# Decoder layer on eight cores: absolute values taken from the unscaled rows, one output step placed later, and the gate product of group 1 drained in two halves

### What does this kernel compute?

```python
def _fp8(x):
    return x.astype(jnp.float8_e4m3fn).astype(jnp.float32)

def _reorder_quantize_x(x, idx):
    scale = jnp.max(jnp.abs(x)) / GLOBAL_DIV
    xr = (x / scale)[:, idx]
    scale_x = jnp.max(jnp.abs(xr), axis=1, keepdims=True) / FP8_MAX
    qx = _fp8(xr / scale_x)
    return (qx, scale_x, scale)

def _qlinear(qx, scale_x, scale, W, idx, out_idx=None):
    Wr = W[:, idx]
    w_scale = jnp.max(jnp.abs(Wr), axis=1, keepdims=True) / FP8_MAX
    qw = _fp8(Wr / w_scale)
    y = qx * scale_x @ (qw * w_scale).T * scale
    ...

qx, sx, sc = _reorder_quantize_x(xf, up_reorder_index)
g = _qlinear(qx, sx, sc, w_gate, up_reorder_index, out_idx=down_reorder_index)
u = _qlinear(qx, sx, sc, w_up, up_reorder_index, out_idx=down_reorder_index)
t = jax.nn.silu(g) * u
qt, st, sct = _reorder_quantize_x(t, down_reorder_index)
y = _qlinear(qt, st, sct, w_down, down_reorder_index)
...
x = x + _L0_attn_ref(_layernorm(x, axis=-1), ...)
x = x + _L0_xattn_ref(_layernorm(x, axis=-1), ctx_512, ...)
x = x + _L0_ffn_ref(_layernorm(x, axis=-1), ...)
```

### Which lines change?

In `y` and `tq` ScalarE takes plain absolute values, and waits for the rows alone and no longer for the factor; the factor moves into VectorE's lift, which becomes a multiply with a per-row factor followed by a maximum. The centred rows in `nrm` of the third norm no longer wait for `rstd`; the row scales `sx` and `st` are computed behind the rounding sum. In group 1 the gate product is drained in two halves, the first on a semaphore of its own (`gate_half`). In ORDER, `D` of (1, 0) stands behind `tq` of (1, 1).

```diff
--- before.py
+++ after.py
@@ -128,8 +128,8 @@
     (1, ('V', 'c', 1, 0)), (1, ('S', 'c', 1, 1)), (1, ('qT', 0)), (0, ('D', 0)), (1, ('V', 'c', 1, 1)),
     (0, ('tT', 1)), (1, ('G', 0)), (1, ('U', 0)), (1, ('h', 0)), (1, ('OT', 'c', 1, 0)), (1, ('Y', 'c', 1, 0)),
     (1, ('ln', 3, 1)), (0, ('D', 1)), (1, ('hk', 0)), (1, ('nrm', 3, 1)), (1, ('tq', 0)), (1, ('y', 1)),
-    (1, ('tT', 0)), (1, ('qT', 1)), (1, ('G', 1)), (1, ('U', 1)), (1, ('h', 1)), (1, ('hk', 1)), (1, ('D', 0)),
-    (1, ('tq', 1)), (1, ('tT', 1)), (1, ('D', 1)),
+    (1, ('tT', 0)), (1, ('qT', 1)), (1, ('G', 1)), (1, ('U', 1)), (1, ('h', 1)), (1, ('hk', 1)), (1, ('tq', 1)),
+    (1, ('D', 0)), (1, ('tT', 1)), (1, ('D', 1)),
 )
 
 NARROW_TILES = ("xT", "qk", "v", "mT", "OT", "Y", "ctxT", "xq", "xk", "xv", "qT", "tT", "D", "turn rows",
@@ -327,6 +327,7 @@
         th_rdy, w_rdy, t_rdy = sem("th_rdy"), sem("w_rdy"), sem("t_rdy")
         out_mul, out_rdy = sem("out_mul"), [sem(f"out_rdy{b}") for b in range(G)]
         v_self = sem("dve_step")
+        gate_half = sem("gate_half_full")
         stood = sem("stood")
 
         def wait_at(eng, semaphore, g, per_group, k):
@@ -775,6 +776,8 @@
                         for c in range(CD):
                             ins = pe.matmul(ps[0:T, h, 0:FH], qT[:, c, :], w[:, c, h * FH:(h + 1) * FH],
                                             start=(c == 0), stop=(c == CD - 1))
+                        if h == 0 and what == "G" and (g, unit[1]) in FAST:
+                            ins.then_inc(gate_half, 1)
                     ins.then_inc(done, 1)
                 elif what == "tT":
                     wait(pe, claim(at, *unit))
@@ -911,10 +914,10 @@
                 elif what == "y":
 
                     b = unit[1]
-                    wait_at(act, yk_rdy, g, G, b + 1)
+                    wait_at(act, xn_rdy[3], g, G, b + 1)
                     if g or b:
                         act.wait_ge(q_rdy, job_at[(g, ("y", b - 1)) if b else (g - 1, ("y", G - 1))])
-                    act.activation(yM, XN[3][:, b, :], ACT.Abs, scale=kMy[:, b:b + 1]).then_inc(abs_rdy, 1)
+                    act.activation(yM, XN[3][:, b, :], ACT.Abs).then_inc(abs_rdy, 1)
                 elif what == "qT":
                     wait(act, filled(at, *unit))
                     act.activation(qT.rearrange("p c t -> p (c t)"), tile(at, *unit)[:].bitcast(F16)[:, 0, 0:CD * T],
@@ -925,15 +928,15 @@
                     act.activation(th, gs, ACT.Tanh, scale=0.5).then_inc(th_rdy, 1)
                 elif what == "tq":
 
-                    b = unit[1]
-                    wait_at(act, tk_rdy, g, G, b + 1)
-                    act.activation(tM, us, ACT.Abs, scale=kMt[:, b:b + 1]).then_inc(abs_rdy, 1)
+                    wait_at(act, t_rdy, g, G, unit[1] + 1)
+                    act.activation(tM, us, ACT.Abs).then_inc(abs_rdy, 1)
                 elif what == "D" and (g, unit[1]) not in FAST:
 
                     b = unit[1]
                     wait(act, filled(at, *unit))
                     if b == 0:
                         wait_at(act, out_st, g, 16 * G, 0)
+                    wait_at(act, tk_rdy, g, G, b + 1)
                     act.activation(OUT[:, b, :], tile(at, *unit)[0:T, 0, 0:D], ACT.Copy,
                                    scale=st_[:, b:b + 1]).then_inc(free_sem(at, *unit), 1)
                 elif what == "tT":
@@ -1127,10 +1130,11 @@
                 dve.wait_ge(hi_rdy, hi_at[at] + 1)
                 dve.tensor_tensor(out, src, hi, ALU.subtract).then_inc(free_sem(at, *unit), 1)
 
-            def round_rows(g, job, x, k, m, s):
-
-                dve.wait_ge(abs_rdy, job)
-                step(dve.tensor_scalar(m, m, SUB, None, ALU.max))
+            def round_rows(g, at, x, k, kM, m, s):
+
+                settled(g)
+                dve.wait_ge(abs_rdy, job_at[at])
+                step(dve.tensor_scalar(m, m, kM, SUB, ALU.mult, ALU.max))
                 settled(g)
                 dve.scalar_tensor_tensor(out=s, in0=x, scalar=k, in1=m, op0=ALU.mult, op1=ALU.add).then_inc(qs_rdy, 1)
 
@@ -1186,8 +1190,8 @@
                     n = unit[1]
                     x = (X1, X2, X3)[n - 1][i]
                     parts = range(G) if n == 1 else unit[2:]
-                    wait_at(dve, ln_rstd[n], g, *((1, 1) if n == 1 else (G, unit[2] + 1)))
                     if n < 3:
+                        wait_at(dve, ln_rstd[n], g, *((1, 1) if n == 1 else (G, unit[2] + 1)))
                         for b in parts:
                             ins = dve.tensor_scalar(XN[n][:, b, :], x[:, b, :], mv[n][:, b, 0:1], rstd[n][:, b:b + 1],
                                                     ALU.subtract, ALU.mult)
@@ -1196,17 +1200,16 @@
 
                         b = unit[2]
                         c = slice(b, b + 1)
-                        step(dve.scalar_tensor_tensor(out=XN[3][:, b, :], in0=x[:, b, :], scalar=mv[3][:, b, 0:1],
-                                                      in1=mask_u[0:T, :], op0=ALU.subtract, op1=ALU.mult))
                         settled(g)
+                        dve.scalar_tensor_tensor(out=XN[3][:, b, :], in0=x[:, b, :], scalar=mv[3][:, b, 0:1],
+                                                 in1=mask_u[0:T, :], op0=ALU.subtract, op1=ALU.mult).then_inc(xn_rdy[3], 1)
+                        wait_at(dve, xn_rdy[3], g, G, b + 1)
                         step(dve.tensor_reduce(ry[:, c], XN[3][:, b, :], AX.X, ALU.max, apply_absolute_value=True))
                         settled(g)
                         step(dve.reciprocal(rry[:, c], ry[:, c]))
                         settled(g)
+                        step(dve.tensor_scalar(kMy[:, c], rry[:, c], FP8_MAX * 2.0 ** 20, None, ALU.mult))
                         step(dve.tensor_scalar(ky[:, c], rry[:, c], FP8_MAX, None, ALU.mult))
-                        step(dve.scalar_tensor_tensor(out=sx[:, c], in0=ry[:, c], scalar=1.0 / FP8_MAX, in1=rstd[3][:, c],
-                                                      op0=ALU.mult, op1=ALU.mult))
-                        dve.tensor_scalar(kMy[:, c], rry[:, c], FP8_MAX * 2.0 ** 20, None, ALU.mult).then_inc(yk_rdy, 1)
                 elif what == "xT" and unit[1] == 1:
                     hi, lo = (xT1[k][:].rearrange("p c n -> p (c n)") for k in range(2))
                     lo_of(at, unit, lo, ps[:, 0, 0:CD * N], hi)
@@ -1302,17 +1305,33 @@
                     stand(dve)
                 elif what == "y":
                     b = unit[1]
-                    round_rows(g, job_at[at], XN[3][:, b, :], ky[:, b:b + 1], yM, yS)
+                    c = slice(b, b + 1)
+                    round_rows(g, at, XN[3][:, b, :], ky[:, c], kMy[:, c], yM, yS)
+                    wait_at(dve, ln_rstd[3], g, G, b + 1)
+                    dve.scalar_tensor_tensor(out=sx[:, c], in0=ry[:, c], scalar=1.0 / FP8_MAX, in1=rstd[3][:, c],
+                                             op0=ALU.mult, op1=ALU.mult).then_inc(yk_rdy, 1)
                     if (g, b) in FAST:
                         dve.wait_ge(qs_rdy, job_at[at])
                         dve.tensor_tensor(yq[:, b, :], yS, yM, ALU.subtract).then_inc(q_rdy, 1)
                 elif what == "G":
 
                     b = unit[1]
-                    wait(dve, filled(at, *unit))
-                    dve.scalar_tensor_tensor(out=gs.rearrange("p (k n) -> p k n", k=2), in0=ps[0:T, :, 0:FH],
-                                             scalar=sx[:, b:b + 1], in1=sgu_bc[0:T, 0].rearrange("p (k n) -> p k n", k=2),
-                                             op0=ALU.mult, op1=ALU.mult).then_inc(free_sem(at, *unit), 1)
+                    wait_at(dve, yk_rdy, g, G, b + 1)
+                    if (g, b) in FAST:
+                        for h in range(2):
+                            if h == 0:
+                                dve.wait_ge(gate_half, FAST.index((g, b)) + 1)
+                            else:
+                                wait(dve, filled(at, *unit))
+                            cols = slice(h * FH, (h + 1) * FH)
+                            ins = dve.scalar_tensor_tensor(out=gs[:, cols], in0=ps[0:T, h, 0:FH], scalar=sx[:, b:b + 1],
+                                                           in1=sgu_bc[0:T, 0, cols], op0=ALU.mult, op1=ALU.mult)
+                        ins.then_inc(free_sem(at, *unit), 1)
+                    else:
+                        wait(dve, filled(at, *unit))
+                        dve.scalar_tensor_tensor(out=gs.rearrange("p (k n) -> p k n", k=2), in0=ps[0:T, :, 0:FH],
+                                                 scalar=sx[:, b:b + 1], in1=sgu_bc[0:T, 0].rearrange("p (k n) -> p k n", k=2),
+                                                 op0=ALU.mult, op1=ALU.mult).then_inc(free_sem(at, *unit), 1)
                 elif what == "U":
                     wait(dve, filled(at, *unit))
                     if g == 0 and unit[1] == 0:
@@ -1337,19 +1356,21 @@
                     settled(g)
```

(10 more changed lines are left out.)

### What does the profiler show before the change?

One profiled execution on the slowest core, in us unless ns is written; L12 is line 12 of the kernel. 1 busy time (PEld: TensorE's weight loads), 2 busy tenths in 40 slices (PEclk: granted clock), 3 DMA queues, 4 the chain that ended last, 5 costly groups with the idle time before them and its releaser, 6 DMA issues.

```text
span 249.2 us, 4563 instructions; the slowest of 8 cores (244.9 to 249.2 us)
## 1 busy us (share of the span) xinstructions
PE 209.0 (84%) x1668; PEld 160.9 (65%) x1668; DVE 165.4 (66%) x372; ACT 84.3 (34%) x165; POOL 97.3 (39%) x119
## 2 busy tenths in 40 slices
PE   7469596989999989999979999999999998760703
PEld 2145254567677978779767989878787786640401
DVE  5685779699977656638558843504677577879581
ACT  2212444120334754457011443711521234432211
POOL 1503486457698887634230160130212233223000
PEclk9858757699999999999997999999999999996575
DMA  4847796344717746790411200010000000000000
GB/s 122 225 135 227 216 280 133 99 134 120 164 68 197 199 94 183 192 197 27 115 27 44 62 0 7 0 24 11 1 3 1 3 0 5 0 16 16 0 18 16
DMA packets 24340, 21.07 MB, mean 85 GB/s; under 512 B 16358, under 2 KB 20302, under 8 KB 24318
## 3 DMA queue, kind: packets, MB, share of 16 engines
q1 hardware_dynamic: 23774, 19.34, 29.4%
q0 software_dynamic: 544, 1.44, 2.2%
HBM read 15.74 MB, written 4.51 MB: 81 GB/s over the span
## 4 chain that ended last, share of the span: by engine, by line
PE 54%; DVE 22%; POOL 6%; DMA 5%; SPq 5%; issue 5%; ACT 3%; DVEq 0%; ACTq 0%; POOLq 0%
PE slot L535 13%; PE slot L633 9%; PE slot L610 7%; DMA QA<-in_wqkT 3%; PE slot L696 3%; PE slot L559 3%; SPq L512 2%; PE slot L776 2%; PE slot L591 2%; PE slot L582 2%; DVE rope L1229 2%; DVE rope L1230 2%; DVE ffn L1135 2%; PE slot L563 1%; PE slot L621 1%
## 5 line engine op out<-in xcount | busy, mean ns | idle before, releaser
L633 PE MATMUL slot<-wo,attn_outT 128*100 128x256 f32 x128 | 28.4, 380 | 0.0
L633 PEld LDWEIGHTS slot<-wo,attn_outT 128*100 128x100 f32 x128 | 21.1, 167 | 6.1 <-issue 0.2
L610 PE MATMUL slot<-V,probs 101*100 101x68 f32 x256 | 24.7, 251 | 0.0
L610 PEld LDWEIGHTS slot<-V,probs 101*100 101x100 f32 x256 | 24.3, 168 | 0.6 <-issue 0.3
L1031 POOL TENSOR_TENSOR rope_sums<-rope 128x200 f32<-128x200 f32 x20 | 13.7, 685 | 27.4 <-DVE rope L1230 26.8
L535 PE MATMUL slot<-xT_lo,wqk_hi 128*128 128x200 f16 x80 | 23.1, 289 | 0.0
L535 PE MATMUL slot<-xT_hi,wqk_hi 128*128 128x200 f16 x80 | 23.1, 289 | 0.0
L535 PE MATMUL slot<-xT_hi,wqk_lo 128*128 128x200 f16 x80 | 23.0, 288 | 0.0
L1018 POOL TENSOR_TENSOR rstd<-var_eps,half 100x1 f32<-100x1 f32 (+1 forms) x10 | 5.9, 586 | 36.5 <-DVE var_eps L1184 36.5
L696 PE MATMUL slot<-bias_pick,bias_rows 64*128 64x200 f16 x40 | 11.3, 282 | 10.4 <-DVE wqk_lo L1147 8.1
L559 PE MATMUL slot<-maskM,idb 100*100 100x400 bf16 x48 | 17.1, 356 | 1.5 <-DMA XK<-xsplit 1.5
(11 more groups left out here) (194 smaller groups left out, 532.4 us busy)
## 6 DMA issues: line engine op xcount, KB each, us to landing
rotated_qk<-split SPq DMA_DIRECT2D x20, 200.0 KB, 2.1
QA<-rotated_qk SPq DMA_DIRECT2D x32, 100.0 KB, 2.9
wo<-in_woT SPq DMA_DIRECT2D x8, 256.0 KB, 3.8
QA<-in_wqkT SPq DMA_DIRECT2D x6, 256.0 KB, 7.8
maskT_m<-in_maskT SPq DMA_DIRECT2D x2, 625.0 KB
XK<-in_wqkT SPq DMA_DIRECT2D x4, 256.0 KB, 6.2
KA<-rotated_qk SPq DMA_DIRECT2D x8, 100.0 KB, 3.4
ffn_rows<-in_w_down SPq DMA_DIRECT2D x2, 352.0 KB, 3.4
```

What stands on the lines that cost most here:

```text
L610: ins = pe.matmul(tile(at, *t)[0:T, n // 4, (n % 4) * W:(n % 4) * W + W], PR[kind][:, p, n * T:(n + 1) * T], v, start=True, stop=True)
L633: ins = pe.matmul(tile(at, *t)[0:T, 0, 0:D], OT[kind][:, c, :], w[:, c, :], start=(c == 0), stop=(c == n - 1))
```

### How long did it take before?

| | |
|---|---|
| time, median of 3 runs | 250.43 us (249.51 to 250.55) |
| the profiled execution's own time | 251.01 us |
| its span on the slowest core (core 5) | 249.2 us |
| spans of the 8 cores | 244.9 to 249.2 us |
| PE busy | 209.0 us (84%) |
| DVE busy | 165.4 us (66%) |
| ACT busy | 84.3 us (34%) |
| POOL busy | 97.3 us (39%) |
| chain that ended last, by engine | PE 54%, DVE 22%, POOL 6%, DMA 5%, ACT 3% |

### What did the forecast say?

The last 40 us were taken as a chain mostly through VectorE; 0.85, 0.75 and 0.2 off, 0.3 added, made -1.5 us if the lift kept its rate. With that doubt it predicted 249.2 us, range 247.9 to 250.8.

### What happened to the run time?

The edit saved 1.3% of the run time.

The changed kernel took 247.0 us (median of its four first runs) against 250.22 for the kernel before: ratio 0.9869, 95% interval 0.9835 to 0.9904. The median counts one run of 265.81 us in which the cores of one die ran slow; the ratios, their intervals and the averages over cores leave such runs out, and the other three took 246.07 to 247.40 us. The profiled execution took 247.4 us, its slowest core (core 7) spans 245.6 us, the others 241.7 to 245.1.

The account below looks back on a forecast made before the run.

Parts of the forecast that it names:

- the last rounding: End of the chain: ScalarE's 0.88 us between VectorE's reciprocal and lift leaves it, 0.98 us off, 0.85 net.
- the gate halves: Group 1's gate products: first half starts about 0.35 us earlier, 0.2 us off at the first product, nothing at the second.
- the norm's wait: Third norm, group 1: VectorE's 0.87 us idle for rstd behind GpSimd's long product goes, counted as 0.75 us.
- worst case: Slow lift on all roundings, 0.3 us of short steps, TensorE order in group 0 swallowing the norm's gain: 251.8 us.
- The late row scale `st`: Last rounding: the row scale now stands inside the rounding and costs 0.07 us.
- The output step's move costs nothing: Last rounding: the output step that filled the gap moves behind the rounding, under the transposes, at no cost.
- The doubt about the lift: All roundings: lift falls to one column per cycle, about +1.5 us in all, nothing left; chance somewhat less than half.
- Losses of short steps: Other roundings: reordered short steps lose a little, +0.3 us.

Follow-up runs that it names:

- the second: The changed kernel run again, unchanged, against the kernel before: 247.01 us, ratio 0.9894 (0.9873 to 0.9916).

### Why was the prediction wrong?

The direction and most terms held, the size did not: 1.2 us were forecast from 250.43 us (249.2, range 247.9 to 250.8), and the kernel went from 250.22 to 247.0 us, ratio 0.9869 (0.9835 to 0.9904).

**The main cause of the gain** is that the centred rows of the third norm no longer wait for `rstd`. That part alone, put into the kernel before (with the row scale `sx`, which needs `rstd`, moved behind the rounding sum), took 1.50 us from the stretch in which the change acts, from TensorE's third attention output projection to the end; the whole change takes 2.08. It made the kernel 0.88% faster (ratio 0.9912, 0.9887 to 0.9936). The second cause is the last rounding, 0.93 us, which ScalarE's absolute values and the output step's new place give together. With 0.17 us for the gate halves that makes 2.60; about 0.5 us of small losses lie between them.

**The step that failed: the norm's wait was counted at one place, and it stood at two.** The prediction took 0.75 us for group 1, b = 0, where VectorE idled 0.87 us behind GpSimd's long product. In group 0, b = 0, 35 us earlier, VectorE idled 0.66 us for `rstd` too, ahead of the normalisation that TensorE waited for (0.61 us idle). No long product ran ahead of `rstd` there, so of the 0.87 us in group 1 only some 0.2 was the product's. From the third to the fourth output projection every core became 0.80 us faster, 24.91 to 24.11, and with the norm's part alone it was 24.11 as well. The prediction looked only at the last 40 us and named group 0 only in its worst case, as a place where the norm's gain could be swallowed. Both signs stood in the profile before: the one line for the four centred rows has 1.5 us of idle time for `rstd`, of which 0.87 was counted, and the chain that ended last runs through `rstd` and the centred rows in group 0 as well. In the other two norms (b = 1) VectorE had not stood for `rstd`, so they gave nothing.

**The norm in group 1: 0.75 us forecast, 0.73 measured.** The idle time of 0.87 us went, but the operation now began while GpSimd's product was still running and took 0.69 us instead of 0.48. With the norm's part alone, put into the kernel before, the time from group 0's second gate product to group 1's first fell by 0.73 us. In the whole change it fell by 0.57, since other parts cost 0.16 there.

**The last rounding: 0.85 forecast, 0.93 measured.** The lift (VectorE's maximum with SUB, now with the factor in it) starts 0.44 us behind the reciprocal's start instead of 1.43 (0.99 us), the factor costs 0.06 us. The late row scale `st`, priced at 0.07, cost nothing: from the start of the rounding sum to that of the subtraction it is 0.98 us in both kernels. With the factor back on ScalarE the time from the second gate product of group 1 to the last transpose was 1.00 us longer.

**"The output step's move costs nothing": right, but it undersold the move.** With the step back at its old place that time was 0.73 us longer, so the early absolute values without the move would have left 0.20 of the 0.93 us. The step had been hidden under ScalarE's pass, and that pass was what the change removed.

**The doubt about the lift: it did not come true.** A slow lift was given somewhat less than half and kept the forecast at 1.2 us, where the sum said 1.5; 1.5 against nothing, weighed by that chance, would have been about 0.8. Its price was not added up rightly either: four wide lifts at 0.36 and four narrow at 0.13 make 2.0 us, not 1.5, and the worst case, all terms kept but the norm's gain, comes to 251.2 us with 1.5 and 251.7 with 2.0, not 251.8. The lift took 584 ns at 704 columns and 352 at 256, against 522 and 286: 0.06 us each, and the price per column unchanged (232 and 236 ns for 448 columns). The Trainium skill, "VectorE: DVE Perf Modes", in its perf-mode tier table, has `tensor_scalar` on fp32 in SBUF at twice the base rate. The trace agrees, also for a per-row factor with a constant: in the kernel before, VectorE's operation with two tensor inputs took 951 ns at 704 columns and 484 at 256, 467 ns for the same 448 columns, twice as much. The prediction had taken its doubt from an operation with two per-row scalars, which took 0.41 us at 256 columns here, before and after. Why that one is slower was not tried.

**Halves of the gate product: 0.2 at the first and nothing at the second, as forecast.** With the changed kernel's gate product in one piece again the first takes 0.17 us more and the second nothing (9.38 and 9.39 us), since there VectorE waits for the end of the up product behind it (0.59 us idle). Between the two kernels alone one sees less, 0.11 us from TensorE's start to tanh: in one piece, but with the new wait ahead of the product, it is 1.89 us against 1.83 before.

**Losses of short steps: 0.3 forecast, about 0.55 measured**: 0.12 us between the fourth output projection and group 0's second gate product, the 0.16 behind it, 0.06 ahead of the last gate product, 0.06 behind the last transpose, and 0.15 in the part where the halves gave 0.17 and yet only 0.02 came off. So the terms make 0.80 + 0.73 + 0.17 + 0.93 - 0.55 = 2.08 us. Which short step costs what was not tried one by one.

**What is left, and why the range missed.** The change takes 2.08 us from every core in that stretch; the first comparison showed 3.3 us and the second 2.7 (ratio 0.9894, 0.9873 to 0.9916). Ahead of the stretch both kernels run the same code. In eight profiles of six kernels the mean core began the third output projection at 158.6 to 159.6 us, with no order between kernels, and the slowest at 160.0 to 161.2; only the first profile of the kernel before had 162.5, and run again it had 160.8. Over 41 runs of the kernel before and 8 of the changed one the mean core went from 246.0 to 243.7 us, 2.3, and the slowest from 247.9 to 245.1, 2.8. The first agrees with 2.08 within its uncertainty (2.0 to 2.6). The further 0.5 us on the slowest core stays open. Scatter over those 8 runs is one answer, but 15 runs of the four variants lean the same way: with each kernel's own stretch taken off, the slowest core reached the third output projection at 161.3 us on average in the 41 runs of the kernel before and at 160.9 in those 15, with a standard error of 0.18 on the difference. No run shows what sets it.

With 2.08 us alone the time would have been 248.1 us from 250.22, inside the range. But 250.22, and the 250.43 from which the forecast started, were high draws: the 41 runs have a median of 249.6 us, and from there 2.08 us lead to 247.5, below the range. So the 0.80 us of group 0 and the high start are enough for the miss.

### What carries over to other kernels?

When a change takes a wait out of a helper or a repeated unit, look up every place where that unit runs, in the whole trace, and compare the idle time of its group in the profile (1.5 us here) with what you have counted (0.87): an in-order engine that idles 0.7 us in one group's step can hold back another group's work. Work that hides under a wait has to move when the wait goes: here three quarters of the last rounding's gain, 0.73 of 0.93 us, hung on the order of two entries. Where TensorE's list of products is unchanged, compare two traces by stretches between the same products on each core; that resolved 0.05 us, where the times of the slowest core scattered by more than 1 us.

### What did the runs show of the hardware?

VectorE and GpSimd held each other up in SBUF, by more than the change's smaller parts are worth. The same VectorE operation on 256 columns, the centred rows, took 0.48 us alone and 0.69 beside GpSimd's product in the changed kernel; the product ended at 208.46, the operation at 208.75. With the factor put back on ScalarE in the last rounding it took 1.03 us, in group 1, b = 1, beside GpSimd's addition of 0.72 us (end at 223.99, the operation's at 224.28). In both cases it ended 0.29 us behind GpSimd. In the changed kernel it had started 0.12 us ahead of that addition and took its 0.48 us, and the addition took 0.95. The Trainium skill, "SBUF — State Buffer", in the section "SBUF: two separate sides", says that the two engines share one pair of ports, which whoever starts first holds for its whole instruction while the other blocks; it counts in a VectorE operation with two inputs in SBUF, as this one, against a GpSimd operation that reads SBUF. The trace agrees that one of the two is held up until the other is done, and on the order in the first and the third case. In the second VectorE's recorded start was 0.02 us the earlier one and it still waited, so a recorded start that close does not tell who came first. What the runs add is the price: one operation started 0.02 instead of 0.12 us ahead of the other engine's, after three short steps before it were reordered, and the chain grew by 0.55 us.
